# First attention from unnormalised x1, without the gather of x1 at sources and without a dense x1

## The diff under test

The first attention no longer gathers x1 at sources. The slots of x1 keep their rows unnormalised; their spread (variance + eps) and their dot products with the attention vector, whose mean is taken off, are kept in SBUF. An edge's source score comes either from the slot scores, looked up by a matmul with a 0/1 matrix and picked by its column, or, where the source has no slot, from dot products and statistics of the gathered x, taken in the message stage. The rows are weighted through the matrix of equal keys instead of being scaled, and the keys are loaded as broadcast rows instead of being transposed. Statistics of dense x move from the message loop to the attention's loop; the dense x1 is neither normalised nor stored, and the next stage reads x and scales by the kept spreads. The sums and the indices of the scatters have four buffers instead of two.

```diff
 # GpSimd
             def gather_ends(g):
                 wait_free(pool, L["tr_b"], g)
+                wait_free(pool, L["sdot"], g)
                 gather(L, g, lambda j: at_tile(src_i, g, j), x[:, :], src_rows)
...
-            def gather_x1(g):
-                wait_free(pool, G["score"], g)
-                gather(G, g, lambda j: at_tile(row_i, back(g), j), x1_table[:, :], own_rows)
...
-                        out=gat_sums[:, :], out_offset=bass.IndirectOffsetOnAxis(ap=add_idx[:, g.b, j:j + 1], axis=0),
-                        in_=sums[:, g.b, j, :], in_offset=None, compute_op=ALU.add).then_inc(G["added"].sem, 16)
-
-            unrolled(pool, (0, gather_x1), (3, add_sums))
+                        out=gat_sums[:, :], out_offset=bass.IndirectOffsetOnAxis(ap=add_idx[:, g.q, j:j + 1], axis=0),
+                        in_=src4[g.q][:, j, :], in_offset=None, compute_op=ALU.add).then_inc(G["added"].sem, 16)
+
+            unrolled(pool, (0, add_sums))
 # SyncE, message stage and attention
-            pipeline(sp, DENSE_FULL, edges((0, load_src_row), (0, load_ea)) + [nodes(0, load_nodes(D, x, 0, "n_row"))] + edges((2, dump), (3, store))
-                     + [nodes(1, zero_sums), nodes(2, store_nodes(D, x1_table, SLOTS))])
+            pipeline(sp, DENSE_FULL, edges((0, load_src_row), (0, load_ea), (2, dump), (3, store))
+                     + [nodes(1, zero_sums)])
...
-            pipeline(sp, STEPS, edges((0, load_own_back(L, x1_table, own2_rows))))
+            def load_keys(g):
+                wait_free4(sp, L["samed"], g)
+                settle(sp)
+                sp.dma_start(keys4[g.q], src_line[bass.ds(back(g).index() * (J * P), J * P)].partition_broadcast(P))\
+                    .then_inc(L["keys"].sems[g.q], 16)
+
+            pipeline(sp, DENSE_FULL, edges((0, load_keys), (0, load_own_back(L, x1_table, own2_rows)))
+                     + [nodes(0, load_nodes(flow["nodes1"], x, 0, "n_ve"))], per=4)
 # TensorE, attention
-            def gat_keys(g):
-                wait_done(pe, L["bcd"], g)
-                transpose_step(L, g, 0, bc, "tr_a", "samed")
+            def gat_lookup(g):
+                wait_done(pe, L["past"], g)
+                wait_previous(pe, L["sel"], g)
+                for j in range(J):
+                    at = slice(j % 2 * T, (j % 2 + 1) * T)
+                    last = te.matmul(ps[0][j // 2][:, at], past_at[g.b][:, j * P:(j + 1) * P], slot_score[:, :], start=True, stop=True)
+                last.then_inc(L["look"].sem, 1)
...
-            pipeline(pe, STEPS, edges((2, gat_project), (1, gat_tile_sums), (0, gat_keys)))
+            pipeline(pe, STEPS, edges((0, gat_lookup), (3, gat_project), (2, gat_tile_sums)), per=4)
 # ScalarE, message stage and attention
-            pipeline(act, DENSE_FULL, edges((1, silu_messages), (0, copy_ends), (0, count_past(0))) + [nodes(1, new_nodes)] + edges((0, count_past(1)), (2, new_x1)))
+            pipeline(act, STEPS, edges((1, silu_messages), (0, copy_ends), (0, count_past(0)), (0, count_past(1)), (2, x1_rows)))
...
-            pipeline(act, STEPS, edges((2, gat_copy_projected), (1, weighted_rows), (1, same_to_bf16), (0, broadcast_keys), (1, gat_copy_sums), (0, exp_scores)))
+            pipeline(act, STEPS, edges((1, exp_scores), (3, gat_copy_projected), (2, same_to_bf16), (2, gat_copy_sums)), per=4)
 # VectorE, message stage
+            def src_sums(g):
+
+                wait_landed(dve, L["gathered"], g)
+                pairs("a", g, src_rows[:, g.b, :, :], J).then_inc(L["a_bn"].sem, 1)
+                dots(src_rows[:, g.b, :, :], vdst_bc, dots4[:, g.b, 1, :], msg_scratch[1]).then_inc(L["sdot"].sem, 1)
+                wait_done(dve, L["a_bn"], g)
+                spread_of(fours(spreads[:, T:2 * T], g), NORM["a"][0][:, g.b, 0:J, 2]).then_inc(L["a_ve"].sem, 1)
...
-            pipeline(dve, DENSE_FULL, late_prep + edges((0, past_blocks), (1, message_sums), (1, x1_sums), (1, keep_found)) + [nodes(0, node1_moments)]
-                     + [(0, inverse_roots, STEPS + 1)] + edges((1, x1_shifts)) + [nodes(0, node1_shifts)], per=4)
+            pipeline(dve, DENSE_FULL, late_prep + edges((0, past_blocks), (1, message_sums), (1, x1_sums), (1, keep_found), (0, src_sums), (1, keep_slot_dots)), per=4)
 # VectorE, attention
+            def past_slots(g):
+                wait_quad(dve, L["keys"], g)
+                wait_free(dve, L["look"], g)
+                v.tensor_scalar(past_at[g.b], keys4[g.q], block_from[:, :], None, ALU.is_ge).then_inc(L["past"].sem, 1)
...
+            def pick_scores(g):
+
+                wait_done(dve, L["look"], g)
+                for j in range(J):
+                    at = slice(j % 2 * T, (j % 2 + 1) * T)
+                    last = v.scalar_tensor_tensor(picked[:, j * T:(j + 1) * T], col_row[:, :], one_of(found_col, back(g), j), ps[0][j // 2][:, at],
+                                                  ALU.is_equal, ALU.mult, accum_out=edge4[:, g.b, 0, j:j + 1])
+                last.then_inc(L["sel"].sem, 1)
...
-                    last = v.tensor_scalar(same[g.b][:, j, 0:n], ps[0][g.b][:, 0:n], key4[:, g.b, 0, j:j + 1], None, ALU.is_equal)
+                    last = v.tensor_scalar(same[g.b][:, j, 0:n], keys4[g.q][:, 0:n], one_of(scol, back(g), j), key4[:, g.b, 0, j:j + 1],
+                                           ALU.is_equal, ALU.mult)
...
-            pipeline(dve, STEPS, edges(
-                (2, add_indices), (0, edge_keys), (1, weight_part(0)), spread[0], (1, weight_rest(0)), spread[1], (1, weight_part(1)), spread[2],
-                (1, weight_rest(1)), spread[3], (1, weight_part(2)), (1, same_sources), (0, edge_scores),
-                (1, keys_apart), (0, add_scores), (0, leaky_scores), (1, keys_of_first), (0, clip_scores)))
+            spread = [(0, spread4(i)) for i in range(J)]
+            pipeline(dve, DENSE_FULL, [once(4, source_rows)] + edges(
+                (2, row_weights), (2, weight_part(0)), (2, same_sources), (2, weight_rest(0)), spread[0], (2, weight_part(1)), spread[1],
+                (2, weight_rest(1)), spread[2], (2, weight_part(2)), spread[3], (0, past_slots), (2, same_earlier),
+                (1, scale_dots), (2, keys_apart), (1, add_others), (1, pick_scores), (2, keys_of_first), (1, add_scores), (0, dst_dots),
+                (1, leaky_scores), (2, add_indices), (1, clip_scores)) + [nodes(0, node1_moments)], per=4)
```

More of the change, by code:

```diff
@@ L148, in wait_free, with wait_free4 @@
         eng.wait_ge(signal.sem, signal.base)
+def wait_free4(eng, signal, g):
+    if isinstance(g.of4, int) and g.of4 == 0:
+        if signal.base:
+            eng.wait_ge(signal.sem, signal.base)
+    else:
+        eng.wait_ge(signal.sem, 4 * signal.per * g.of4 + (signal.base + signal.per * (g.q - 3)))
 def wait_previous(eng, signal, g):
@@ L262, in table @@
             return nc.dram_tensor(name, (rows, F), fp32, kind="Internal").ap()
-        x1_table, x2_table, h1_table, x3_table = (table(f"{n}_table", SLOTS + N_NODES) for n in ("x1", "x2", "h1", "x3"))
+        x1_table = table("x1_table", SLOTS)
+        x2_table, h1_table, x3_table = (table(f"{n}_table", SLOTS + N_NODES) for n in ("x2", "h1", "x3"))
         y_nodes = table("y_nodes", N_NODES)
@@ L329, in gnn_program @@
         block_from = sb("block_from", [P, 1])
-        scol, srcb, hits, bases = (sb(n, [P, T]) for n in ("scol", "srcb", "hits", "bases"))
+        scol, srcb, hits = (sb(n, [P, T]) for n in ("scol", "srcb", "hits"))
+        FIX_VAR = 2 * T + DENSE_STEPS * DJ
+        spreads, eps_of = sb("spreads", [P, FIX_VAR + 1]), sb("eps_of", [P, FIX_VAR])
+        fix_root, fix_dot, open_root = sb("fix_root", [P, 1]), sb("fix_dot", [P, 1]), sb("open_root", [P, 1])
+        dots4 = sb("dots4", [P, 2, 2, J])
         found_at = sb("found_at", [P, STEPS * 2 * J])
@@ L358, in gnn_program @@
         max_extra = sb("max_extra", [P, 4, HEADS])
+        wgat_c, diff = diag[:, 2, :], diag[:, 3, :]
+        found_col, col_row, other_score, dst_root, is_dst = (max_row[:, :, :, :].rearrange("p n h q -> p (n h q)")[:, i * T:(i + 1) * T] for i in range(5))
         def ring(name, width=F, dt=fp32):
@@ L406, in gnn_program @@
         past = same_bf[:, :, 0, :]
+        keys4 = [node_out[:, q // 2, (q % 2) * J:(q % 2 + 1) * J, :].rearrange("p j f -> p (j f)") for q in range(4)]
+        past_at = [own_rows[:, b, :, :].rearrange("p j f -> p (j f)") for b in range(2)]
+        picked = junk[:, :, :, :].rearrange("p b j f -> p (b j f)")
         open_row = sb("open_row", [P, F])
@@ L489, in gnn_program @@
         src4 = [rows[:, b, :, :] for rows in (src_rows, sums) for b in range(2)]
+        row4 = [rows[:, b, :, :] for rows in (acc, msg) for b in range(2)]
         block = ctx.enter_context(nc.Block())
@@ L662, in _ @@
             pipeline(sp, DENSE_FULL, [nodes(5, store_h1), nodes(5, store_y), nodes(3, store_nodes(D, x2_table, SLOTS))]
```

(118 more changed lines are left out.)

189 lines of the change are left out of this document (93 added, 96 removed).

## The computation

```python
def _layernorm(x, axis=-1, eps=1e-05):
    m = jnp.mean(x, axis=axis, keepdims=True)
    v = jnp.var(x, axis=axis, keepdims=True)
    return (x - m) / jnp.sqrt(v + eps)

# L0: messages silu-like of [x[src], x[dst], edge_attr] @ W.T, summed at dst
# L1: the first attention, on edges (src, dst): its target is src, its source row is dst
    h = jnp.matmul(node_states, kernel)
    scores = jax.nn.leaky_relu(score_dst[dst] + score_src[src], negative_slope=LEAKY_SLOPE)
    scores = jnp.exp(jnp.clip(scores, -2.0, 2.0))
    scores_sum = jax.ops.segment_sum(scores, dst, num_segments=n_nodes)
    out = jax.ops.segment_sum(h[src] * (scores / scores_sum[dst])[:, None], dst, num_segments=n_nodes)
...
    edge_index = jnp.stack([src, dst])
    edge_index_t = jnp.stack([src, dst], axis=1)
    x = _layernorm(x + _L0_gnn_ref(x, edge_attr_64, L0_gnn_W, L0_gnn_b, src, dst), axis=-1)
    x = _layernorm(x + _L1_gnn_ref(x, edge_index_t, L1_gnn_kernel, L1_gnn_kernel_attention), axis=-1)
    x = _layernorm(x + _L2_gnn_ref(x, edge_index, 0, ...), axis=-1)
    x = _layernorm(x + _L3_gnn_ref(x, edge_index, ...), axis=-1)
```

## Baseline

| | |
|---|---|
| median of 3 runs | 3006.35 us |
| span of the profiled execution | 3006.1 us |
| busy: TensorE / VectorE / ScalarE / GpSimd | 60% / 76% / 67% / 63% |
| message stage, 230 to 520 us: VectorE, ScalarE, GpSimd busy; DMA share | 236.5, 241.0, 216.0 of 290 us; 0.90 |
| attention, 520 to 1060 us: VectorE, ScalarE, GpSimd busy; DMA share | 359.8, 225.9, 418.0 of 540 us; 0.39 |
| TensorE's granted clock in these two stretches | 0.77 and 0.70 |

### Profiler output for the unedited kernel

One profiled execution on the slowest core, in us unless ns is written; L12 is line 12 of the kernel. 1 busy time (PEld: TensorE's weight loads), 2 busy tenths in 40 slices (PEclk: granted clock), 3 DMA queues, 4 the chain that ended last, 5 costly groups with the idle time before them and its releaser, 6 DMA issues.

```text
span 3006.1 us, 52096 instructions
## 1 busy us (share of the span) xinstructions
PE 1807.8 (60%) x9371; PEld 1345.6 (45%) x9371; DVE 2283.2 (76%) x8672; ACT 2025.1 (67%) x5239; POOL 1892.8 (63%) x1801
## 2 busy tenths in 40 slices
PE   5676666454455443777777666665775666635552
PEld 4665655333333332554544433334654555524442
DVE  7878888766666663777777688885886899888883
ACT  5888888444343442787777688883554888858885
POOL 7777776688888886433333366646775766426765
PEclk8777777677677765799888898997998888855555
DMA  6988998333333333899999788986886888834441
GB/s 204 305 297 293 299 297 282 89 62 62 63 58 62 62 62 70 286 338 340 318 335 329 284 274 291 300 280 192 260 258 202 296 295 289 272 122 160 159 159 50
DMA packets 286383, 650.54 MB, mean 216 GB/s; under 512 B 54376, under 2 KB 87795, under 8 KB 286315
## 3 DMA queue, kind: packets, MB, share of 16 engines
q1 hardware_dynamic: 207531, 536.49, 51.9%
q0 software_dynamic: 78784, 113.38, 17.1%
HBM read 342.76 MB, written 310.83 MB: 217 GB/s over the span
## 4 chain that ended last, share of the span: by engine, by line
DVE 17%; ACT 13%; issue 9%; DMA 9%; PE 8%; DVEq 1%; POOL 1%; SPq 1%; ACTq 0%; POOLq 0%
ACT node_out L1212 7%; DVE n_stats L1500 4%; DMA acc_dump<-acc 4%; PE ps L1045 3%; DMA node_in<-x_table 3%; DMA node_in<-y_nodes 2%; ACT node_x2t L1212 2%; DVE acc L1553 2%; PE ps L1056 2%; DVE node_in L2001 1%; PE ps L1165 1%; DVE node_in L1863 1%; DVE fix_acc L1939 1%; ACT node_x2t L1313 1%; PE ps L1038 1%
## 5 line engine op out<-in xcount | busy, mean ns | idle before, releaser
L1212 ACT ACTIVATE node_out<-node_in,n_shift,n_root 128x128 f32<-128x128 f32 (+1 forms) x1176 | 470.0, 486 | 91.2 <-DVE n_shift L1517 91.2
L760 POOL DMA_INDIRECT sums<-gat_sums,dst_safe_i x196 | 185.7, 947 | 307.0 <-DVE pre L1863 252.9
L828 POOL DMA_INDIRECT gat_sums<-sums,add_idx x196 | 321.0, 1638 | 66.8 <-issue 58.8
L881 POOL DMA_INDIRECT out_dram<-node_x2t,out_index x196 | 210.6, 1074 | 169.2 <-ACT node_x2t L1212 109.4
L1500 DVE BATCH_NORM_STATS2 n_stats<-node_in 128x6 f32<-128x256 f32 (+1 forms) x784 | 279.1, 418 | 29.0 <-DMA node_in<-y_nodes 15.9
L768 POOL DMA_INDIRECT src_rows<-x_table,row_i x200 | 200.8, 1004 | 127.7 <-issue 53.0
L768 POOL DMA_INDIRECT sums<-x_table,row_i x192 | 191.9, 999 | 95.5 <-issue 50.3
L760 POOL DMA_INDIRECT own_rows<-x_table,row_i x196 | 192.3, 981 | 65.9 <-issue 54.6
L768 POOL DMA_INDIRECT own_rows<-in_x_dram,dst_safe_i x196 | 192.4, 981 | 59.8 <-issue 57.0
L760 POOL DMA_INDIRECT src_rows<-in_x_dram,src_i x196 | 190.6, 973 | 60.3 <-issue 60.3
L1221 ACT ACTIVATE t_a<-ps 128x512 f32<-128x512 f32 (+1 forms) x198 | 116.9, 590 | 150.0 <-PE ps L925 149.8
(11 more groups left out here) (364 smaller groups left out, 6657.5 us busy)
## 6 DMA issues: line engine op xcount, KB each, us to landing
x_table<-node_out SPq DMA_DIRECT2D x144, 512.0 KB
own_rows<-x_table SPq DMA_DIRECT2D x245, 256.0 KB, 3.1
node_in<-x_table SPq DMA_DIRECT2D x96, 512.0 KB
x_table<-new_rows SPq DMA_DIRECT2D x147, 256.0 KB
gat_sums<-node_x2t SPq DMA_DIRECT2D x49, 528.0 KB
acc_dump<-acc SPq DMA_DIRECT2D x98, 264.0 KB
node_sums<-gat_sums SPq DMA_DIRECT2D x48, 528.0 KB
node_in<-in_x_dram SPq DMA_DIRECT2D x48, 512.0 KB
```

Source lines behind the costliest of these rows:

```text
L760: g_.indirect_dma_start(out=to[:, g.b, j, 0:width], out_offset=None, in_=tab, in_offset=bass.IndirectOffsetOnAxis(ap=indices(j), axis=0)). ...
L828: g_.indirect_dma_start(out=gat_sums[:, :], out_offset=bass.IndirectOffsetOnAxis(ap=add_idx[:, g.b, j:j + 1], axis=0), in_=sums[:, g.b, j, ...
L881: g_.indirect_dma_start(out=out[:, :], out_offset=bass.IndirectOffsetOnAxis(ap=out_index[:, t:t + 1], axis=0), in_=wide_new[:, g.b, j, :], ...
L1212: last = sc.activation(to[0:pn, g.b, j, :], rows[0:pn, g.b, j, 0:F], ACT.Identity, bias=NORM[k][2][0:pn, g.b, j:j + 1], scale=root[0:pn, j ...
```

## Timing with the edit

New time over old: 0.9849, so faster.

The changed kernel takes 2953.59 us (median of 4 runs, 2946.68 to 2958.05) against 2999.86 us before (4 runs): a ratio of 0.9849, 95% interval 0.9811 to 0.9886. A second set of runs on another occasion gave 2949.93 against 2999.89 us, a ratio of 0.9825 (0.9792 to 0.9858).

What follows compares the result with a forecast made beforehand. GpSimd was taken to bound the attention, with VectorE the limit after the change; 3006 - 68 (attention) + 20 (fill and preparation) - 5 (message stage) = 2953 us, taken as 2955, range 2900 to 3005 us.

Steps and rivals of the forecast that it cites:

- What bounds the attention, and what the removed gathers give: Attention: GpSimd bound, 12.9 us a step of four gathers and four scatters; without gathers, 49 steps save 68 us.
- That VectorE becomes the limit: Attention: VectorE, working about 8.8 us a step before, gains work to about 11.5 us and sets the pace.
- GpSimd's groups of scatters: Attention: four scatters of 1.55 us, three gaps of 0.3 us and 2.6 us of waiting, 9.7 us.
- the four pairs of dense statistics: Attention, VectorE: added work of 1.7 us a step, 0.42 us each.
- the four picks of a score by its column: Attention, VectorE: added picks of 196 columns, estimated at 0.37 us each.
- the dot products that went: Attention, VectorE: four dot products lost, 1.1 us a step.
- The small operations: Attention, VectorE: added work estimated at 0.6 us a step.
- the comparison of keys: Attention, VectorE: added comparison of 512 keys, 0.5 us a step.
- Fill and preparation: Longer pipeline fill and serial preparation between the stages give back some 20 us.
- The message stage: Pace stays at eight gathers, 10.2 us a step; less traffic may be worth 5 us.
- strongest way to the other side: Message stage: held gather buffers add 1 us a step; with VectorE at 12.9 us in attention, about 3070 us.
- That later stages keep their work: Stages after the attention: work unchanged, with no term for them in the sum.

## Afterwards

### Why the prediction was right, and where its errors cancelled

**What bounds the attention, and what the removed gathers give: right.** GpSimd issued four gathers and four scatters a step and set its pace, 12.64 us; the change took the gathers away. This is the main cause of the measured gain: the stretch from the first to the last scatter fell from 617.4 to 524.4 us, and with four gathers a step put back on GpSimd, and all else as changed, it took 620.6 us and the kernel 3053.9 us.

**That VectorE becomes the limit: right, but its step was mis-sized, and it isn't the only limit.** Its step was put at about 11.5 us and measured 10.58 us (10.83 in the loop, without the steps at both ends), so 93 us were gained where 68 were forecast. VectorE waits for no other engine there, and with three of four pairs of dense statistics left out its step in the loop fell to 9.92 us. But GpSimd's groups of scatters, put at 9.7 us by the forecast, have no slack either: each waits for the landing of the one before, 3.6 us in the timeline instead of 2.6, with loads in flight beside it. With less work on VectorE the loads came earlier, and the wait was 2.6 us again. No run separated the two limits. The forecast of VectorE's step added mean durations of rows; in the timeline of the changed kernel the four pairs of dense statistics begin 0.355 us apart though each row lasts 0.417 us, and the four picks of a score by its column begin 0.34 us apart though each lasts 0.41 us. The same holds for the dot products that went: four of them took 0.85 us in the timeline before, not 1.1, which takes back most of this. The Trainium skill, page "Perfetto Trace Analysis", section "Optimizing Scalar/DVE Operations", says that the profiled latency of such an operation has a part that overlaps with the next instruction; this trace agrees, with some 0.06 us for a pair. The larger part of the miss is elsewhere. The small operations, for which 0.6 us were added, came to about as much as before, some 1.05 us a step in both timelines, and the comparison of keys with the weights and spread rows around it went from 4.4 to 3.6 us.

**Fill and preparation: the sign was right.** Some 20 us were put down for them, and from the last gather of the message stage to the first scatter of the attention it took 9.8 us more, 65.9 instead of 56.1.

**The message stage: wrong in sign.** It was to gain 5 us from less traffic, and its gathers did become a little shorter at `dst`; but the stage ended 8.7 us later. The idle time before the gathers at sources rose from 60.3 to 70.9 us, and before the others not at all (59.8 and 59.7 us). Only the buffers of the gathers at sources are now also held by VectorE's statistics and dot products, and in twelve of the thirteen places with idle time the gather began 0.77 us after the last of these dot products. This is what the prediction named as its strongest way to the other side, at 0.2 us a step instead of 1. The trace shows the hold, and no run took it away.

**That later stages keep their work: true, and the step from their work to their time failed.** From the end of the attention to the last stage the two profiles differ by 0.3 us. But the last stage went from 299.8 to 324.3 us with the same instructions in the same numbers. Its ScalarE loads a table of 1.28 us before each silu; before, the load ran ahead of the wait for TensorE's transposes, and in the changed program that wait came to stand ahead of the load, on a register operation. With the order of two waits in the source exchanged, the stage took 304.0 us twice, and the kernel 2930.2 us beside 2949.9 us of the changed one. With the load put behind the waits in the kernel before, the stage took 332.2 us and that kernel 3038.6 us. Why the changed program has the register operation there was inferred and not tested.

In sum: 25 us more gained in the attention and 10 us less lost in the preparation were offset by 24.5 us in the last stage and 14 us in the message stage. That the forecast of 2955 us came so close to the 2953.6 us measured is luck: these cancelled, and several terms didn't hold.

### What to carry to other kernels

When an engine that issues indirect DMAs sets the pace, an issue that is taken away is worth its full duration and gap, until the next engine's work or the landing of the scatters takes over. Compute that limit from the spacing of starts in the timeline, not from mean durations, and look at which transfers stand beside the landing, since they move with the engine that releases them. Compare all stages of the two traces, the untouched ones too: here a change in other stages moved a wait to the other side of a table load. Where a stage loads a table in each step, look at which side of the load the idle time lies on, and write the waits so that the load comes ahead of the one that ends last.

### What the runs showed of the hardware

- A table load took 1.283 us in every row, and where no wait stood between them the silu began 0.02 us behind the load's end. With 22 of the 26 loads behind the wait for TensorE the last stage took 324.1 us, and with 4 of them there 304.0 us. The Trainium skill, page "ScalarE: Activation LUTs", section "What ACT_TABLE_LOAD costs", gives 1283 ns for the load and about 1380 ns more for a drain. The trace agrees on the first, and shows no gap of the second's size between the load and the silu.
- Groups of four accumulating scatters, each waiting for the landing of the one before, began no less than 9.6 us apart in any of these traces: 9.86 us with 2.6 us of waiting with VectorE's work cut, and 10.96 us with 3.6 us of waiting in the changed kernel, with the load of dense x starting 2.6 us into the group.
- Executions of the same kernel differ by some 10 us at the stage of `x2`: its indirect gathers spanned 493.3 us in one execution of the changed kernel and 483.5 us in another. Totals that differ by less are better told apart by stages.
